# An early gelu on constants on ScalarE, and the ranking of one batch behind the first fc1 on TensorE

## The chip, the core and the metric

The kernel runs on one core of a Trainium2 chip. The metric is the device time of one execution in microseconds. A core has five engines with an instruction queue each: TensorE (PE in the rows; its weight loads are PEld), VectorE (DVE), ScalarE (ACT), GpSimd (POOL), and SyncE (SP), which issues most of the transfers. Each works through its queue in order, and they wait for each other by semaphores.

## What is computed

A transformer layer on x of 8 batches, 512 tokens and 128 channels, in float32: layer norm, causal attention with 16 heads of 8 channels, residual; then a second layer norm and a mixture of 8 experts, of which each token takes its two best, residual. From the reference, cut:

```python
x = x + attn(layernorm(x), W_qkv, b_qkv, W_proj, b_proj)   # causal softmax, 16 heads
xf = layernorm(x).reshape(-1, 128)
top_vals, top_idx = top_k(xf @ Wg, 2)
comb = einsum(one_hot(top_idx), softmax(top_vals)) * alpha
for e in range(8):
    a = gelu(layernorm_e(xf) @ fc1_w[e] + fc1_b[e], approximate=True)
    out = out + (a @ fc2_w[e] + fc2_b[e]) * comb[:, e:e + 1]
x = x + out
```

## The kernel before

**Attention** runs in 32 groups (8 batches, 4 heads each), of 11 units. For each unit TensorE forms the logits twice: pass 1 for the row maxima, pass 2 (24 units later, LAG) for the exponentials, which ScalarE takes (exp, into `probs`). GpSimd cuts `probs` to the causal part, TensorE multiplies it by v into `acc_bank`, ScalarE copies that out (`pv_out`, tile `oT`), SP stores it to DRAM (`o_store`). When a batch's four groups are stored, SP loads its outputs and its softmax sums back (`o_load`, tiles `onT` and `sums`), VectorE inverts the sums (`o_invert`), they go through DRAM once more (`o_spread`), and `proj` and the residual follow.

**Routing** of a batch b: `r_stats`, `r_agg`, `r_root` (GpSimd raises the variances to the power -0.5, tile `rstd_two`), `r_z` (VectorE makes `z`), `zT` and `gate` on TensorE, `r_top` (VectorE finds the two best experts, tile `sel`), `r_exp` (GpSimd, tile `second`), `r_comb` (VectorE, weights). `rank`: eight small matmuls over `sel` count for each token how many tokens ahead of it took the same expert; VectorE (`put_places`) makes row numbers of them (`pos`). `dispatch`: eight indirect scatters by GpSimd write the rows of z to each expert's region in `z_dram`.

**Expert tiles**: 39 tiles of 256 rows. SP loads the rows (`z_in`) and the expert's weights (`w_in`); TensorE turns the rows (`turn_z`), ScalarE scales them (`hdnT`), TensorE does fc1 (4 blocks, 8 matmul instructions), ScalarE gelu (`hidden`), TensorE fc2 into `acc_bank`, VectorE adds the bias (`yT`), TensorE turns back (`turn_y`), VectorE weighs (`y`), GpSimd scatters to `y_dram` (2 scatters a tile). The first 17 tiles need only the dispatch of batches 0 to 5; the rest wait for all eight. At the end SP loads `y_dram` and VectorE adds the pairs to x.

**What sets the order.** One list, `schedule`, is written at build time; each engine's queue is that list cut to the steps that concern it (`walk`). Attention is a loop over n; a step is placed at a number n by `at`, in ROUTE plus 44 for each batch, less SOONER. The loop ends at n = 383; what is placed later goes to `late`, and there the table LATE sets its place among the expert tiles: place 3 i lies behind fc1 of tile i, 3 i + 1 behind turn_z of tile i + 1 and turn_y of tile i - 1, 3 i + 2 behind fc2 of tile i; -1 lies ahead of the first tile.

The steps `xnT`, `q`, `k`, `v`, `maxT`, `proj`, `zT`, `gate` and `rank` share one PSUM bank, `misc`. When such a step is added, TensorE's part is put there, and the part of the engine that reads the bank is put in as a "read" later, at `read_misc()`: when the next such step is added, or at the start of the next place. For `rank` the reader is `put_places` on VectorE.

ScalarE's tables are loaded by an instruction of its own (ACT_TABLE_LOAD), which is put in ahead of the first function that the loaded table lacks. Exp, copy and identity are served by the table of the start; the first gelu needs another.

Of the kernel before, what the change touches and what calls it, by code (L numbers as in the profile page):

```python
# [10 lines left out]
ACT = mybir.ActivationFunctionType  # L11
AX = mybir.AxisListType

P = 128
# [13 lines left out]
UNITS = len(UNIT)  # L28
# [3 lines left out]
LAG = 24  # L32
# [14 lines left out]
BY_SCALAR = (("stack", 0, 0, 1, 0), ("stack", 0, 0, 2, 0), ("stack", 0, 1, 2, 0))  # L47
SOONER = {(6, "o_invert"): 8, (6, "o_spread"): 8, (6, "o_scale"): 8, (6, "proj"): 8, (6, "r_stats"): 8,
          (6, "r_agg"): 10, (6, "r_root"): 8, (6, "r_z"): 8, (6, "zT"): 3, (6, "gate"): 3,
          (6, "r_top"): 3, (6, "r_exp"): 3, (6, "r_copy"): 3, (6, "r_comb"): 6, (6, "rank"): 6}  # L50
TABLE = ("t_count", "t_span", "t_owner", "t_expert", "t_row")
SLOTS = 6
P_RING = 12
# [15 lines left out]
def build(nc, x, wqT, wkT, wvT, bq, bk, bv, wpT, bp, wg, alpha, wpack, out):  # L69
# [7 lines left out]
    G = B * NG  # L77
# [7 lines left out]
    def at(n, *stage):  # L85
        extra.setdefault(n, []).append(stage)
# [35 lines left out]
    for i in range(EARLIEST):  # L122
        at(FIRST_LOADS, "load", i)
    at(40, "init_rows")
    for i in range(2):
        for part in range(PARTS):
            at(1 + 3 * i + part, "stack", 0, i, part, 1)
# [90 lines left out]
    with ExitStack() as ctx:  # L218
        def sb(name, shape, dt=F32, life=ctx):
            return life.enter_context(nc.sbuf_tensor(name, shape, dt))  # L220
# [16 lines left out]
        minus_half = sb("minus_half", [P, 2, NT])  # L237
# [27 lines left out]
        var_two = sb("var_two", [P, 2, NT])  # L265
        rstd_two = sb("rstd_two", [P, 2, NT])
        ratio = sb("ratio", [P, NT])

        z = sb("z", [P, 2, 2, NT, ROW])
        zT = sb("zT", [P, T])  # L270
# [115 lines left out]
        def wait(eng, semaphore, value):  # L386
            if value > 0:
                eng.wait_ge(semaphore, value)
# [6 lines left out]
        def columns(n, slot):  # L395

            _, _, w, heads = unit_of(n)
            return slots[:, slot, 0:len(heads) * w].rearrange("p (h w) -> p h w", w=w)

        def probs_of(n):  # L400
            _, _, w, heads = unit_of(n)
            return probs[:, n % P_RING, 0:len(heads) * w].rearrange("p (h w) -> p h w", w=w)
# [12 lines left out]
        def wait_filled(eng, stage):  # L415
            wait(eng, s_fill, misc_no[stage] + 1)

        def projected(b, name):

            return slots[:, 0, :] if (name, b) == ("k", 0) else misc[:, :]  # L420
# [7 lines left out]
        def half(bank, i):  # L428
            return bank[:, TILE * (i % 2):TILE * (i % 2) + TILE]

        def aux(i, column):
            first = F + NK * C + column
            return w_in[:, i % W_RING, first:first + 1]
# [3 lines left out]
        def walk(handlers, fills_misc=False):  # L437

            for s in schedule:
                if s[0] == "read" and not fills_misc:  # L440
                    s = s[1]
                elif s[0] in MISC and not fills_misc:
                    continue
                if s[0] in handlers:
                    handlers[s[0]](*s[1:])
# [302 lines left out]
        @block.scalar  # L748
        def _(act):
            def copy_misc(stage, dst):  # L750
                wait_filled(act, stage)
                act.activation(dst, misc[:, :], ACT.Copy).then_inc(s_free, 1)

            def turn_xn(b):
                copy_misc(("xnT", b), xnT[:, :])

            def biased(b, i, name):
                wait_filled(act, (name, b))
                if b > 0:
                    wait(act, s_split[i], split_no[("split", b - 1, i, 3)] + 1)  # L760
                act.activation(qk32[:, i, :], projected(b, name), ACT.Identity, bias=bqk_s[:, i:i + 1]).then_inc(s_free, 1)

            def split(b, i, step):

                if step == 0 and b > 0:
                    for half in range(2):
                        act.wait_ge(s_stack[i][(b - 1) % 2][half], 16 * PRODUCTS * ((b - 1) // 2 + 1))
                if step == 0:
                    wait(act, s_free, misc_no[(("q", b), ("k", b))[i]] + 1)
                if step % 2 == 0:  # L770
                    wait(act, s_split[i], split_no[("split", b, i, step)])
                    act.activation(parts[:, i, step // 2, :], qk32[:, i, :], ACT.Copy).then_inc(s_split[i], 1)

            def stack_up(b, i, part, half):

                if ("stack", b, i, part, half) not in BY_SCALAR:
                    return
                wait(act, s_split[i], split_no[("split", b, i, PART_STEP[part])] + 1)
                act.wait_ge(s_zero[i][b], 1)
                for product in range(PRODUCTS):  # L780
                    if STACKED[i][product] == part:
                        rows = slice(product, product + ROW_STEP * (D - 1) + 1, ROW_STEP)
                        act.dma_start(stack[i][b % 2][rows, H // 2 * half:H // 2 * (half + 1), :],
                                      parts[P // 2 * half:P // 2 * (half + 1), i, part, :])\
                           .then_inc(s_stack[i][b % 2][half], 16)

            def pass2(n):
                slot = slot_no[("pass2", n)] % SLOTS
                wait(act, s_pass2, n + 1)
                if n >= P_RING:  # L790
                    old_g, old_u = divmod(n - P_RING, UNITS)
                    row = NT - UNIT[old_u][0]
                    wait(act, s_pv, NT * old_g + PV_ORDER.index(row) + 1)
                act.activation(probs_of(n), columns(n, slot), ACT.Exp, scale=SCALE).then_inc(s_exp, 1)  # L794

            def pv_out(g):
                wait(act, s_pv, NT * (g + 1))
                wait(act, s_ostore[g % 2], 16 * (g // 2))
                act.activation(oT[:, g % 2, :], acc_bank[:, :], ACT.Copy).then_inc(s_pvout, 1)

            def put_v(b):
                wait_filled(act, ("v", b))
                if b == 0:
                    act.wait_ge(s_vinit, 1)
                wait(act, s_pv, (b - 1) * NG * NT)
                act.activation(v1[:, b % 2, :, :, 0:D], misc[:, :].rearrange("p (n h d) -> p n h d", h=H, d=D), ACT.Copy)\
                   .then_inc(s_free, 1)

            def copy_z(b):
                wait(act, s_z, b + 1)  # L810
                act.activation(z[:, b % 2, 1, :, 0:C], z[:, b % 2, 0, :, 0:C], ACT.Copy).then_inc(s_copy, 1)

            def turn_z(i):
                wait(act, s_tz, i + 1)
                act.wait_ge(s_win[i % W_RING], 16 * (i // W_RING + 1))
                wait(act, s_h, NK * (i - 1))
                act.activation(hdnT[:, i % 2, :], half(slots[:, NK, :], i), ACT.Identity, scale=aux(i, 0), bias=aux(i, 1))\  # L817
                   .then_inc(s_hdn, 1)

            def fc1(i):  # L820
                wait(act, s_y, i - 1)
                for k in range(NK):
                    wait(act, s_h, NK * i + k + 1)
                    act.activation(hidden[:, i % 2, k, :], half(slots[:, k, :], i), ACT.Gelu_apprx_tanh, bias=aux(i, 2 + k))\  # L824
                       .then_inc(s_gelu, 1)

            walk({"xnT": turn_xn, "v": put_v, "q": lambda b: biased(b, 0, "q"), "k": lambda b: biased(b, 1, "k"),
                  "split": split, "stack": stack_up, "pass2": pass2, "pv_out": pv_out,
                  "zT": lambda b: copy_misc(("zT", b), zT[:, :]),
                  "r_copy": copy_z, "turn_z": turn_z, "fc1": fc1})  # L830


        @block.vector
        def _(dve):
# [22 lines left out]
            def aggregate(*_):  # L857
                mean_variance()
                dve.tensor_scalar(var_eps[:, :], mean_var[:, :, 1], EPS, None, ALU.add).then_inc(s_var, 1)
                variance_no[0] += 1  # L860
# [427 lines left out]
```

## Time and profile before

| | us |
|---|---|
| Median of 3 runs (558.22 to 559.41) | 558.31 |
| The profiled execution | 557.32 |
| Its span, from the first to the last instruction | 555.6 |
| TensorE busy | 477.6 (86%) |
| VectorE busy | 372.9 (67%) |
| GpSimd busy | 373.3 (67%) |
| ScalarE busy | 327.2 (59%) |

Attention fills the first 369 us, the expert tiles the rest to 532, the last sums and stores the remainder. The change lies where the two meet. Times in rows count from the span's start. A queue's name (SPq, POOLq) in place of an engine means its sequencer, which issues transfers. PEclk is the TensorE clock that was granted, as a share of 2.4 GHz; 0.50 is its lower level, 1.2 GHz.

### The profile page before, as it was taken

What the parts mean: (1) busy time and instruction counts of PE and PEld (TensorE: products, weight loads), DVE (VectorE), ACT (ScalarE), POOL (GpSimd) and SP (SyncE); (2) the same over time, 40 slices, a digit from 0 to 9 for tenths busy, and PEclk for the clock granted to TensorE, in tenths of its full rate; (3) what the DMA queues carried; (4) which work ended last, traced back from release to release, by engine and by line L of the source; (5) the groups of instructions that cost most, each with busy time, mean ns of one, the idle gap of its engine ahead of it and who ended that gap; (6) DMA issues with size and microseconds to landing.
All of it is one profiled execution on the core that took longest, in us unless ns stands there. A gap on an engine that the chain in (4) does not pass through costs nothing.

```text
span 555.6 us, 11819 instructions
## 1 busy us (share of the span) xinstructions
PE 477.6 (86%) x3278; PEld 283.9 (51%) x3310; DVE 372.9 (67%) x1318; ACT 327.2 (59%) x661; POOL 373.3 (67%) x719
## 2 busy tenths in 40 slices
PE   3379999998998898898898998789999999999910
PEld 1135343443443444444343443258888888888800
DVE  4588878889789889899988899653555222222225
ACT  2137786776676676675776765755555555555500
POOL 5956675586987887886896876857667745454420
PEclk9779999999999999999999999979999999999965
DMA  2323133133234223224223301268846976665049
GB/s 62 92 57 105 65 91 116 55 99 118 77 88 131 75 83 115 88 86 110 94 74 92 113 31 53 86 189 268 291 147 209 305 244 183 209 182 171 24 136 318
DMA packets 56022, 71.30 MB, mean 128 GB/s; under 512 B 11278, under 2 KB 42738, under 8 KB 55958
## 3 DMA queue, kind: packets, MB, share of 16 engines
q1 hardware_dynamic: 51126, 61.76, 36.7%
q0 software_dynamic: 4544, 8.54, 4.5%
q8 instruction: 27, 0.44, 0.3%
q14 instruction: 37, 0.30, 0.2%
q10 hardware_dynamic: 288, 0.26, 0.1%
HBM read 36.96 MB, written 21.40 MB: 105 GB/s over the span
## 4 chain that ended last, share of the span: by engine, by line
PE 52%; DVE 16%; POOL 10%; issue 10%; SPq 6%; DMA 4%; ACT 1%; ACTq 0%; POOLq 0%; another core or an unknown queue 0%; DVEq 0%
PE slots L722 12%; PE acc_bank L731 11%; PE slots L631 7%; PE acc_bank L663 6%; PE slots L648 5%; SPq L479 4%; POOL z_dram L1195 4%; POOL probs L1212 3%; DVE masked L917 3%; PE misc L599 3%; DVE row_max L911 2%; DVE z L870 2%; DMA y_in<-y_dram 2%; PE slots L714 1%; PE slots L739 1%
## 5 line engine op out<-in xcount | busy, mean ns | idle before, releaser
L794 ACT ACTIVATE probs<-slots 128x512 f32<-128x512 f32 (+1 forms) x352 | 185.5, 562 | 88.8 <-PE slots L648 82.9
L917 DVE CUSTOM_DVE_ANT_0 masked<-slots,causal_row 128x512 bf16<-128x512 f32 (+1 forms) x256 | 148.8, 615 | 20.6 <-PE slots L631 20.5
L631 PE MATMUL slots<-stack_k,stack_q 125*128 125x256 bf16 (+3 forms) x512 | 128.4, 307 | 22.8 <-DVE row_max L917 8.8
L1212 POOL TENSOR_SCALAR_AFFINE_SELECT probs<-probs 128x128 f32<-128x128 f32 (+2 forms) x352 | 115.9, 350 | 42.7 <-ACT probs L794 38.9
L648 PE MATMUL slots<-stack_q,stack_k 128*128 128x384 bf16 (+3 forms) x507 | 124.2, 300 | 3.1 <-DMA stack_q<-max_rows 2.9
L1242 POOL DMA_INDIRECT y_dram<-y,z_in x78 | 76.7, 983 | 59.3 <-DVE y L1086 42.7
L824 ACT ACTIVATE hidden<-slots,w_in 128x256 f32<-128x256 f32 x156 | 66.9, 474 | 67.4 <-PE slots L722 65.3
L663 PE MATMUL acc_bank<-probs,v 128*32 128x512 f32 (+3 forms) x1024 | 95.5, 446 | 3.0 <-POOL probs L1212 2.8
L631 PEld LDWEIGHTS slots<-stack_k,stack_q 125*128 125x128 bf16 x512 | 48.3, 100 | 96.4 <-DVE row_max L917 50.4
L1195 POOL DMA_INDIRECT z_dram<-z,pos x64 | 63.7, 995 | 33.5 <-DVE pos L1013 19.1
L722 PE MATMUL slots<-hdnT,w_in 128*128 128x256 f32 x312 | 75.3, 385 | 1.4 <-ACT hdnT L817 0.7
L731 PE MATMUL acc_bank<-hidden,w_in 128*128 128x256 f32 x312 | 74.1, 380 | 0.0
L911 DVE TENSOR_REDUCE row_max<-slots 128x2 f32<-128x512 f32 (+1 forms) x96 | 63.4, 689 | 13.8 <-PE slots L631 12.2
L722 PEld LDWEIGHTS slots<-hdnT,w_in 128*128 128x128 f32 x312 | 59.8, 193 | 10.0 <-issue 1.9
L648 PEld LDWEIGHTS slots<-stack_q,stack_k 128*128 128x128 bf16 x512 | 45.9, 98 | 27.0 <-issue 7.1
L731 PEld LDWEIGHTS acc_bank<-hidden,w_in 128*128 128x128 f32 x312 | 56.6, 191 | 6.0
L1086 DVE TENSOR_TENSOR y<-slots,z_in 128x256 f32<-128x256 f32 x39 | 16.6, 424 | 53.8 <-PE slots L739 53.8
L1080 DVE TENSOR_SCALAR yT<-acc_bank,w_in 128x256 f32<-128x256 f32 x39 | 18.8, 481 | 43.8 <-PE acc_bank L731 43.8
L663 PEld LDWEIGHTS acc_bank<-probs,v 128*32 128x32 f32 x1024 | 20.5, 108 | 36.6 <-POOL probs L1212 16.7
L817 ACT ACTIVATE hdnT<-slots,w_in 128x256 f32<-128x256 f32 x39 | 21.8, 558 | 2.9 <-PE slots L714 2.9
L917 DVE DVE_READ_ACCUMULATOR2_ANT row_max<- 128x1 f32 x256 | 20.7, 81 | 0.0
L627 PE MATMUL slots<-causal,ident_b 128*128 128x256 bf16 (+1 forms) x69 | 20.3, 294 | 0.4 <-DVE row_max L917 0.4
(156 smaller groups left out, 519.5 us busy)
## 6 DMA issues: line engine op xcount, KB each, us to landing
w_in<-in_wpack SPq DMA_DIRECT2D x39, 516.0 KB, 3.8
o_dram<-oT SPq DMA_DIRECT2D x32, 256.0 KB, 2.2
stack_k<-parts SPq DMA_DIRECT2D x95, 64.0 KB
stack_q<-parts SPq DMA_DIRECT2D x93, 64.0 KB
z_in<-z_dram SPq DMA_DIRECT2D x39, 132.0 KB, 4.1
y_in<-y_dram SPq DMA_DIRECT2D x8, 512.0 KB, 7.3
xt<-in_x SPq DMA_DIRECT2D x8, 256.0 KB, 3.7
onT<-o_dram SPq DMA_DIRECT2D x8, 256.0 KB
```

The costliest lines, as they stand in the source:

```text
L631: mm = pe.matmul(cols[:, i, :], q[0:K1, hh, blk * P:blk * P + P], k[0:K1, hh, 0:w], start=len(heads) == 1, stop=True, skip_group_check=True)
L648: mm = pe.matmul(cols[:, i, :], k[0:K2, hh, blk * P:blk * P + P], q[0:K2, hh, blk * P:T], start=True, stop=True)
L663: mm = pe.matmul(acc_bank[32 * h:32 * h + 32, row * P:T], v1[:, b % 2, row, HPG * hg + h, :], p, start=(row == 0), stop=(row == PV_ORDER[- ...
L722: pe.matmul(half(slots[:, k, :], i), weights(i)[:, k * P:k * P + P], hdnT[:, i % 2, :], start=True, stop=True)\
L731: mm = pe.matmul(half(acc_bank[:, :], i), weights(i)[:, F + k * C:F + k * C + C], hidden[:, i % 2, k, :], start=k == 0, stop=k == NK - 1)
L794: act.activation(probs_of(n), columns(n, slot), ACT.Exp, scale=SCALE).then_inc(s_exp, 1)
L824: act.activation(hidden[:, i % 2, k, :], half(slots[:, k, :], i), ACT.Gelu_apprx_tanh, bias=aux(i, 2 + k))\
L911: dve.tensor_reduce(largest, columns(n, slot), AX.X, ALU.max).then_inc(s_max, 1)
L917: dve.tensor_tensor_reduce(out=masked[:, n % MASKED, 0:w], in0=slots[:, slot, 0:w], in1=causal_row[:, T - w:T], scale=1.0, scalar=NEG, op0 ...
L1195: pool.indirect_dma_start(out=z_dram[:, :], out_offset=bass.IndirectOffsetOnAxis(ap=pos[:, b % 2, i:i + 1], axis=0), in_=z[:, b % 2, j, n, ...
L1212: pool.affine_select(out=diag, in_=diag, compare_op=ALU.is_ge, fill=0.0, base=0, pattern=[[0, len(heads)], [1, P]], channel_multiplier=-1) ...
L1242: pool.indirect_dma_start(out=y_dram[:, :], out_offset=bass.IndirectOffsetOnAxis(ap=z_in[:, i % Z_RING, n, ID:ID + 1].bitcast(U32), axis=0 ...
```

## The change

ScalarE runs one gelu, on a column of the constants in `minus_half`, into a new tile `unread_gelu` that nobody reads; it stands at n = 376, behind the last exp. The table load goes ahead of it. And SOONER for `rank` of batch 6 goes from 6 to 3: its number becomes 6 * 44 + 124 - 3 = 385 in place of 382, so it no longer falls into the loop and goes by LATE to place 0, behind fc1 of tile 0.

```diff
-          (6, "r_top"): 3, (6, "r_exp"): 3, (6, "r_copy"): 3, (6, "r_comb"): 6, (6, "rank"): 6}
+          (6, "r_top"): 3, (6, "r_exp"): 3, (6, "r_copy"): 3, (6, "r_comb"): 6, (6, "rank"): 3}
...
     at(40, "init_rows")
+    at(G * UNITS + LAG, "init_gelu")
...
+        unread_gelu = sb("unread_gelu", [P, 1])
...
+            def init_gelu():
+                act.activation(unread_gelu[:, :], minus_half[:, 0, 0:1], ACT.Gelu_apprx_tanh)
...
-                  "r_copy": copy_z, "turn_z": turn_z, "fc1": fc1})
+                  "r_copy": copy_z, "init_gelu": init_gelu, "turn_z": turn_z, "fc1": fc1})
```

TensorE at the end of attention, before (line numbers of the changed kernel are higher by 2 on TensorE, by 2 to 5 on the others); L663 is the last product with v, L698 to L704 the ranking of batch 6, L714 the turn of tile 0, L722 its fc1, L731 its fc2:

```order
L663 MATMUL acc_bank<-probs,v 32x128 x4
L698 MATMUL misc<-sel,tri_b 128x32
L700 MATMUL misc<-sel,ones_b 128x24
L700 MATMUL misc<-sel,ones_b 128x16
L700 MATMUL misc<-sel,ones_b 128x8
L704 MATMUL misc<-sel,ones_b 128x8 x4
L714 MATMUL slots<-ident,z_in 128x128 x2
L722 MATMUL slots<-hdnT,w_in 128x256 x4
L714 MATMUL slots<-ident,z_in 128x128 x2
L731 MATMUL acc_bank<-hidden,w_in 128x256 x4
```

The same place in the changed kernel:

```order
L665 MATMUL acc_bank<-probs,v 32x128 x4
L716 MATMUL slots<-ident,z_in 128x128 x2
L724 MATMUL slots<-hdnT,w_in 128x256 x4
L700 MATMUL misc<-sel,tri_b 128x32
L702 MATMUL misc<-sel,ones_b 128x24
L702 MATMUL misc<-sel,ones_b 128x16
L702 MATMUL misc<-sel,ones_b 128x8
L706 MATMUL misc<-sel,ones_b 128x8 x4
L716 MATMUL slots<-ident,z_in 128x128 x2
L733 MATMUL acc_bank<-hidden,w_in 128x256 x4
```

The ranking's eight matmuls moved from ahead of the first turn to behind the first fc1.

VectorE behind the weights of batch 6, before; place_of to pos is `put_places` of batch 6, RECIPROCAL is `o_invert` of batch 7, yT and y belong to tile 0:

```order
L999 TENSOR_TENSOR z<-alpha_of,gates 128x4
L1006 TENSOR_TENSOR place_of<-misc,base 128x32
L1008 TENSOR_TENSOR base<-misc,base 128x8
L1010 TENSOR_TENSOR by_place<-pick,place_of 128x32 x2
L1012 TENSOR_REDUCE pos_f<-by_place 128x8
L1013 CAST pos<-pos_f 128x8
L930 RECIPROCAL sums<-sums 128x64
L1080 TENSOR_SCALAR yT<-acc_bank,w_in 128x256
L1086 TENSOR_TENSOR y<-slots,z_in 128x256
```

And in the changed kernel:

```order
L1004 TENSOR_TENSOR z<-alpha_of,gates 128x4
L935 RECIPROCAL sums<-sums 128x64
L1011 TENSOR_TENSOR place_of<-misc,base 128x32
L1013 TENSOR_TENSOR base<-misc,base 128x8
L1015 TENSOR_TENSOR by_place<-pick,place_of 128x32 x2
L1017 TENSOR_REDUCE pos_f<-by_place 128x8
L1018 CAST pos<-pos_f 128x8
L1085 TENSOR_SCALAR yT<-acc_bank,w_in 128x256
L1091 TENSOR_TENSOR y<-slots,z_in 128x256
```

The reader of the ranking moved from ahead of the reciprocal to behind it. The queues of GpSimd and SP are as before.

ScalarE, before; z is the second copy of z of batch 6 (`r_copy`), oT the last copy of attention's output:

```order
L794 ACTIVATE probs<-slots 128x512 x2
L811 ACTIVATE z<-z 128x4x128
L799 ACTIVATE oT<-acc_bank 128x512
L817 ACTIVATE hdnT<-slots,w_in 128x256
L824 ACT_TABLE_LOAD
L824 ACTIVATE hidden<-slots,w_in 128x256 x4
```

And in the changed kernel:

```order
L796 ACTIVATE probs<-slots 128x512 x2
L813 ACTIVATE z<-z 128x4x128
L816 ACT_TABLE_LOAD
L816 ACTIVATE unread_gelu<-minus_half 128x1
L801 ACTIVATE oT<-acc_bank 128x512
L822 ACTIVATE hdnT<-slots,w_in 128x256
L829 ACTIVATE hidden<-slots,w_in 128x256 x4
```

The table load moved from between hdnT and the first gelu to ahead of the last oT.

## Rows read from the trace of the kernel before

**Rows 1.** Page: chain that ended last; transfers, with us from issue to landing.

```profile
PE 52%; DVE 16%; POOL 10%; issue 10%; SPq 6%; DMA 4%; ACT 1%; ACTq 0%; POOLq 0%; another core or an unknown queue 0%; DVEq 0%
...
o_dram<-oT SPq DMA_DIRECT2D x32, 256.0 KB, 2.2
```

**Rows 2.** Chain of waits, 340 to 412 us: start us, us, what.

```profile
369.91 0.20 DVE sel L983
...
370.24 0.18 PE misc L698
...
371.63 3.33 PE slots L722 x8
374.96 0.43 PE slots L714 x2
...
379.17 0.22 PE slots L739 x2
...
393.69 1.73 PE slots L722 x8
395.41 0.48 PE misc L585 x4
```

**Rows 3.** ScalarE in order: start, us, operation, [idle before, releaser].

```profile
366.63 0.68 ACT L811 ACTIVATE z<-z 128x512 f32<-128x512 f32 x1
369.16 0.60 ACT L799 ACTIVATE oT<-acc_bank 128x512 f32<-128x512 f32 x1 [1.85 <-PE acc_bank L663]
370.92 0.56 ACT L817 ACTIVATE hdnT<-slots,w_in 128x256 f32<-128x256 f32 x1 [1.17 <-PE slots L714]
371.50 1.28 ACT L824 ACT_TABLE_LOAD   x1
372.80 0.97 ACT L824 ACTIVATE hidden<-slots,w_in 128x256 f32<-128x256 f32 x2
```

**Rows 4.** VectorE in order of time, the same columns.

```profile
373.10 0.18 DVE L1006 TENSOR_TENSOR place_of<-misc,base 128x32 f32<-128x32 f32 x1
...
373.98 0.17 DVE L1013 CAST pos<-pos_f 128x8 uint32<-128x8 f32 x1
377.34 0.55 DVE L930 RECIPROCAL sums<-sums 128x64 f32<-128x64 f32 x1 [3.19 <-DMA sums<-o_dram]
377.81 0.39 DVE L1080 TENSOR_SCALAR yT<-acc_bank,w_in 128x256 f32<-128x256 f32 x1
...
393.91 1.21 DVE L870 TENSOR_SCALAR z<-xt,mean_var,rstd_two 128x128 f32<-128x128 f32 x4 [1.49 <-POOL rstd_two L1144]
```

**Rows 5.** SP's queue in order of time: start, us to issue.

```profile
368.20 1.91 SPq L501 DMA_DIRECT2D o_dram<-oT  x2
...
373.45 0.56 SPq L509 DMA_DIRECT2D onT<-o_dram  x1
374.06 0.58 SPq L510 DMA_DIRECT2D sums<-o_dram  x1
```

**Rows 6.** GpSimd in order of time.

```profile
374.43 1.03 POOL L1195 DMA_INDIRECT z_dram<-z,pos  x1 [2.62 <-DVE pos L1013]
...
383.35 0.96 POOL L1195 DMA_INDIRECT z_dram<-z,pos  x1 [0.30 <-issue]
384.62 1.00 POOL L1242 DMA_INDIRECT y_dram<-y,z_in  x1 [0.30 <-issue]
...
391.20 0.98 POOL L1242 DMA_INDIRECT y_dram<-y,z_in  x1 [0.30 <-issue]
392.18 1.70 POOL L1144 TENSOR_TENSOR rstd_two<-var_two,minus_half 128x8 f32<-128x8 f32 x1
...
397.56 0.98 POOL L1242 DMA_INDIRECT y_dram<-y,z_in  x1 [1.17 <-DVE y L1086]
```

**Rows 7.** Stretches: length, busy us of each engine, PEclk, DMA share, GB/s.

```profile
371.00:372.00 1.00, 0.37 (x2) 0.38 (x3) 0.96 (x2) 0.98 (x2) 0.82 (x1) 1.00 0.73 270
372.00:373.00 1.00, 1.00 (x4) 0.78 (x3) 0.86 (x7) 0.99 (x2) 0.00 (x0) 0.53 0.59 99
```

## Prediction

> **What bounds the kernel now.** I read the chain of waits first, then each engine in order of time around the place that the diff touches, and last the granted clock there. Over the whole span TensorE holds 52% of the chain, VectorE 16%, GpSimd 10% [rows 1]. So a time has to be read from the stage, which here is the passage from attention to the first expert tiles, 366 to 400 us.
>
> At its start the chain runs from VectorE's sel (369.91) to the ranking on TensorE (370.24) to the first fc1 (371.63) [rows 2]: TensorE waits for the choice of experts of batch 6 before it turns the first tile, although the turning doesn't need it. The eight matmuls of the first fc1 take 3.33 us, the same eight take 1.73 at 393.69 [rows 2]. The granted clock says why: 1.00 in 371 to 372, where TensorE was busy for 0.37 us, then 0.53 in the next microsecond [rows 7], a fall to the lower level (1.2 of 2.4 GHz) behind that gap.
>
> On ScalarE the last copy of attention's output (oT) waits 1.85 us for TensorE, and the gelu table load (1.28) stands between the first hdnT and the first gelu [rows 3].
>
> On VectorE, the five instructions that turn the ranking into positions run from 373.10 to 374.15. Behind them the reciprocal of the softmax sums of batch 7 sits idle for 3.19 us, until the sums come back from DRAM at 377.34 [rows 4].
>
> On GpSimd, dispatch of batch 6 starts at 374.43, 0.28 behind the positions, and then the queue is never empty: eight dispatch scatters, six scatters of y, and the power for batch 7's second layer norm (rstd_two) at 392.18 [rows 6]. VectorE waits 1.49 us for that power before it makes z of batch 7 [rows 4], and z is what TensorE turns at 395.41 [rows 2]. So in the trace GpSimd's late queue already ends the wait of VectorE there, and TensorE has only a sliver in hand: z is complete at 393.91 + 1.21 = 395.12, TensorE begins at 395.41, behind its fc1 (393.69 + 1.73). The slack is 0.29 us.
>
> **The change, part by part.**
>
> *Table load moved.* On ScalarE the copy of z ends at 366.63 + 0.68 = 367.31, and the next instruction waits until 369.16 [rows 3]. Into these 1.85 us come the load (1.28) and one gelu of a single column; no such instruction is in the trace, so its price lies between nothing and one hidden gelu of 256 columns (0.97 / 2 = 0.49). 1.28 + 0.49 = 1.77 still fits, with 0.08 over. I take it as hidden. If the cover were gone, oT would be late by as much, and all that follows from it with it, as a rival shows below. What the old place gives back is small: the first gelu began at 372.80 [rows 3], when at the lower clock the first of four fc1 blocks (3.33 / 4 = 0.83 behind 371.63, 372.46) was 0.34 old, and the later gelus wait for TensorE anyway.
>
> The Trainium skill, page "ScalarE: Activation LUTs", section "What ACT_TABLE_LOAD costs", counts a drain of about 1380 ns to the 1283 ns of the load, 2.66 us for a switch. The load's 1.28 agrees [rows 3]; the drain doesn't show, as the load starts 0.02 behind hdnT's end (370.92 + 0.56) and gelu 0.02 behind the load. By the page, 367.31 + 2.66 + 0.49 = 370.46, so oT would be 1.3 late and the time 565.8, the direction of the rival on oT.
>
> *Ranking behind the first fc1, TensorE.* The eight ranking matmuls cost the same in either place; with the turn behind them they take 0.68 us (370.24 to hdnT's start at 370.92) [rows 2, 3]. What changes is who waits: the first turn no longer needs sel, so it can run at 369.1, when the last probabilities product is done (that is what oT's start shows), if its tile has landed. The next limit is oT on ScalarE, done at 369.16 + 0.60 = 369.76, so hdnT starts 1.16 us earlier than 370.92, and fc1 near 370.5. With the gap that much shorter the clock may hold, which would give another 3.33 - 1.73 = 1.60 and, on the turn behind, 0.43 - 0.22 = 0.21. TensorE's possible gain: 1.16 to 2.97 us.
>
> *The reader of the ranking, VectorE.* This part decides. The ranking's reader is placed where the shared misc bank is next read, and with the ranking behind the first fc1 that is behind the reciprocal of batch 7: five instructions jump from ahead of the reciprocal to behind it, as the order of VectorE shows. The reciprocal can't go before the sums land. Their load is issued at 374.06, and it is tied to the store of oT, which SP's queue shows in 368.20 to 370.11 [rows 5]; neither moves as long as oT doesn't. So the reciprocal still starts at 377.34, the positions begin where yT began (377.81), and end 1.05 later, at 378.86 instead of 374.15: 4.71 us later. Bounds of this: the flight of the sums is 377.34 - 374.64 = 2.70; the median of the stores of oT lands in 2.2 [rows 1], so with GpSimd's scatters out of the way it could be 0.5 sooner; I allow as much later. I take none.
>
> *First price, yT.* yT of tile 0 moves behind the positions, from 377.81 to 378.86, done at 379.25, and TensorE's turn of it goes from 379.17 to about 379.3. So all that TensorE won is spent in waiting there, and it leaves this point 0.1 late. That alone would be no change.
>
> *Second price, GpSimd.* Dispatch starts 4.71 later, at 379.14. From 374.43 to 392.18 the queue had no wait but the 0.30 us between its instructions, so its length can't shrink: 8 dispatch scatters from 374.43 to 383.35, 6 of y from 384.62 to 391.20 [rows 6]. rstd_two starts at 396.89 in place of 392.18, VectorE's z at 398.62 and is done at 399.83. TensorE, ready at 395.5, waits to 399.83: 4.71 - 0.29 = **4.42 us** late. VectorE stands still for it as well, with yT of tile 4 behind z in its queue. Nothing gives this back later: by 397.56 GpSimd had caught up with VectorE (it waits 1.17 for y) [rows 6], so from there everything follows TensorE's tiles, and dispatch of batch 7, the second table and the late tiles all hang on results behind this point.
>
> *Third price, the clock.* TensorE idles for over 4 us ahead of 399.83 (or about 2.7, if the earlier wait for yT has already cost it a low stretch, which this wait then swallows). From oT's start (369.16) to the first fc1 (371.63) are 2.47 us, in which TensorE did 0.68 of work; some 1.8 us of idle were followed by the fall [rows 2, 3, 7]; so I expect one here. Its price goes by the one in the trace, 1.60 + 0.21 = **1.8 us**. Bounds: nothing, and twice that, 3.6.
>
> *Sum.* The profiled execution took 557.32 us around a span of 555.6. 557.32 + 4.42 + 1.81 = 563.5. The median of the runs shown, 558.31, lies 0.99 above it, and the forecast is made for the median: **564.5 us**.
>
> **The rivals.**
>
> *The clock holds.* The wait of GpSimd costs TensorE 4.42 and the matmuls behind it run at full clock: 562.7. For it: a clock that falls isn't certain for a gap of another shape. Against: this gap is longer than the one that cost 1.60 on the first fc1.
>
> *The clock stays low longer.* Twice the price: 566.3. For it: the gap is over twice as long. Against: the only stretch here ends with one fc1 and the turn behind it.
>
> *oT is late.* If load and gelu hold ScalarE past 369.16, oT, its store, the sums, the positions, dispatch and TensorE's restart all shift by the same amount. From the rows, with as much again as the load's 1.28 ahead of it, the end is 367.31 + 2.56 + 0.49 = 370.36, 1.2 late: 565.7. Against: the 0.02 us on both sides of the load in the trace.
>
> *Not slower.* The positions aren't held: the sums land so early that the reciprocal waits for nothing, and TensorE keeps its gain. The point is exact: with positions 0.29 late or less (by 374.44) z comes in time. Then the time is 557.32 - 1.16 - 1.81 + 0.99 = 555.3 with the clock held, 557.1 without. Against: the sums' load isn't even issued before 374.06, and the reciprocal and five instructions come after its flight.
>
> *No change.* The lateness of dispatch is swallowed: rstd_two isn't what z waits for. 558.3. Against: the 1.49 us that z waited for exactly this [rows 4].
>
> **How the numbers follow.** Forecast 0.62 (its own range 563.4 to 565.4, from the 0.5 us on the sums and the clock's price), clock holds 0.15, low clock longer 0.08, oT late 0.08, no change 0.04, not slower 0.03. A measurement of this kernel tells about 0.2% from no change, 1.1 us; all of the first four lie beyond it. So slower 0.93, same 0.04, faster 0.03. The range takes in the case without the clock (562.7, less 0.5 for the sums) and oT late with a bit: 562.0 to 566.4; outside are the two that aren't slower, part of the long low clock, and tails.
>
> **What the profile of the changed kernel would show.** ScalarE: the table load near 367.3, oT still at 369.2. TensorE: first fc1 near 370.5, at 1.73 or 3.33; then a wait for yT until 379.3. VectorE: reciprocal at 377.3 with a wait of about 4 us, positions behind it. GpSimd: idle from 372 to 379.1, rstd_two at 396.9. TensorE: a wait for z to 399.8, and after it a fall of the granted clock. I am wrong if the reciprocal runs well before 377, if z of batch 7 starts before 397, or if TensorE is busy between 396 and 399.

## The result, and the profile after

| | before | changed |
|---|---|---|
| median of 10 runs each, us | 557.79 | 562.59 |
| lowest to highest, us | 555.69 to 559.41 | 561.19 to 565.07 |
| profiled execution, us | 557.32 | 561.65 |
| its span, us | 555.6 | 559.8 |

The ratio is 1.0090, 95% interval 1.0071 to 1.0109: the change costs 5.0 us (4.0 to 6.1) of 557.79. The time lies in the range of the prediction and on the side that it forecast; the forecast of 564.5 is 1.9 above it, and the forecast's own narrower range, 563.4 to 565.4, lies above it too.

ScalarE in order of time (start, us, operation, idle before and releaser), the changed kernel:

```profile
365.98 0.68 ACT L813 ACTIVATE z<-z 128x512 f32<-128x512 f32 x1
366.68 1.28 ACT L816 ACT_TABLE_LOAD   x1
367.97 0.20 ACT L816 ACTIVATE unread_gelu<-minus_half 128x1 f32<-128x1 f32 x1
368.08 0.58 ACT L801 ACTIVATE oT<-acc_bank 128x512 f32<-128x512 f32 x1
368.56 0.56 ACT L822 ACTIVATE hdnT<-slots,w_in 128x256 f32<-128x256 f32 x1
369.97 1.77 ACT L829 ACTIVATE hidden<-slots,w_in 128x256 f32<-128x256 f32 x4 [0.85 <-PE slots L724]
```

The load is where z's copy has just ended, and hdnT and gelu no longer have it between them, as in [rows 3]. oT begins 1.08 us sooner than in [rows 3]. Single executions differ by that much at this place (368.71 and 370.00 in two of the kernels below), so I compare the times behind it both as they stand and counted from oT.

TensorE, the same columns:

```profile
366.81 1.16 PE L665 MATMUL acc_bank<-probs,v 128*32 128x384 f32 x20
367.90 0.44 PE L716 MATMUL slots<-ident,z_in 128*128 128x128 f32 x2
369.26 1.97 PE L724 MATMUL slots<-hdnT,w_in 128*128 128x256 f32 x8 [0.92 <-ACT hdnT L822]
371.06 0.18 PE L700 MATMUL misc<-sel,tri_b 128*128 128x32 bf16 x1
...
377.78 0.44 PE L741 MATMUL slots<-ident,yT 128*128 128x128 f32 x2 [2.43 <-DVE yT L1085]
```

The first fc1 comes 2.37 us sooner than in [rows 2], takes 1.97 in place of 3.33, and doesn't wait for sel. Nearly all of it has gone by the turn of yT at 377.78, in a wait of 2.43 for yT: counted from oT that turn is only 0.3 sooner than in [rows 2]. VectorE shows why:

```profile
375.88 0.55 DVE L935 RECIPROCAL sums<-sums 128x64 f32<-128x64 f32 x1 [3.81 <-DMA sums<-o_dram]
376.35 0.13 DVE L1011 TENSOR_TENSOR place_of<-misc,base 128x32 f32<-128x32 f32 x1
...
377.17 0.17 DVE L1018 CAST pos<-pos_f 128x8 uint32<-128x8 f32 x1
377.25 0.48 DVE L1085 TENSOR_SCALAR yT<-acc_bank,w_in 128x256 f32<-128x256 f32 x1
...
396.96 1.21 DVE L875 TENSOR_SCALAR z<-xt,mean_var,rstd_two 128x128 f32<-128x128 f32 x4 [5.71 <-POOL rstd_two L1149]
```

The positions, which ended ahead of the wait for the sums in [rows 4], now stand behind it, and yT behind them. GpSimd:

```profile
377.63 1.03 POOL L1200 DMA_INDIRECT z_dram<-z,pos  x1 [6.93 <-DVE pos L1018]
378.97 0.96 POOL L1200 DMA_INDIRECT z_dram<-z,pos  x1 [0.30 <-issue]
...
387.81 1.00 POOL L1247 DMA_INDIRECT y_dram<-y,z_in  x1 [0.30 <-issue]
...
394.25 0.98 POOL L1247 DMA_INDIRECT y_dram<-y,z_in  x1 [0.30 <-issue]
395.23 1.69 POOL L1149 TENSOR_TENSOR rstd_two<-var_two,minus_half 128x8 f32<-128x8 f32 x1
...
401.49 0.98 POOL L1247 DMA_INDIRECT y_dram<-y,z_in  x1 [2.05 <-DVE y L1091]
```

Dispatch begins 3.20 us later than in [rows 6], the power 3.05 later: between them the queue ran as before and passed the lateness on. The chain of waits behind it (start us, us, what):

```profile
395.23 1.70 POOL rstd_two L1149
...
398.32 1.08 PE misc L587 x4
399.40 0.43 PE slots L716 x2
399.83 0.43 PE slots L741 x2
400.25 2.24 PE acc_bank L733 x8
402.50 0.81 PE misc L692 x8
```

TensorE turns z of batch 7 at 398.32, 2.91 later than in [rows 2], and had waited 4.07 for it. The granted clock is the column ahead of the last two in these stretches (length, busy us of PE, PEld, DVE, ACT, POOL, PEclk, DMA share, GB/s):

```profile
378.00:379.00 1.00, 1.00 (x7) 0.90 (x6) 0.42 (x1) 0.00 (x0) 0.69 (x2) 1.00 0.01 1
...
396.00:397.00 1.00, 0.00 (x0) 0.00 (x0) 0.04 (x1) 0.00 (x0) 0.93 (x1) 1.00 0.01 0
397.00:398.00 1.00, 0.00 (x0) 0.00 (x0) 1.00 (x4) 0.00 (x0) 0.89 (x1) 0.88 0.00 0
398.00:399.00 1.00, 0.68 (x4) 0.71 (x5) 0.60 (x3) 0.00 (x0) 0.69 (x2) 0.50 0.16 66
...
401.00:402.00 1.00, 1.00 (x6) 0.90 (x5) 0.00 (x0) 0.01 (x1) 0.51 (x1) 0.92 0.98 395
```

At the end of the wait the clock falls to the lower level. The four groups ahead of L692 took 0.48, 0.22, 0.22 and 1.73 before and 1.08, 0.43, 0.43 and 2.24 now: 1.53 us more. At 403.31, the end of L692, the changed kernel is 4.45 behind (398.86 before), and the span ends 4.2 behind.

### The profile page after: what moved, and what is told of

The parts are those of the page before. It is cut to its first block, busy times and chain, and to the rows that moved or that the text cites. A ratio compares the mean times of both kernels' runs of the same rounds, so it can differ in the third digit from the quotient of the medians.

```text
span 559.8 us, 11820 instructions
## 1 busy us (share of the span) xinstructions
PE 477.7 (85%) x3278; PEld 284.1 (51%) x3310; DVE 372.3 (67%) x1318; ACT 327.2 (58%) x662; POOL 372.9 (67%) x719
## 4 chain that ended last, share of the span: by engine, by line
PE 48%; DVE 17%; POOL 11%; issue 10%; SPq 5%; DMA 4%; ACT 2%; ACTq 0%; POOLq 0%; another core or an unknown queue 0%; DVEq 0%
PE acc_bank L733 10%; PE slots L724 10%; PE slots L633 7%; PE acc_bank L665 6%; PE slots L650 5%; SPq L481 4%; POOL z_dram L1200 4%; POOL probs L1217 3%; DVE masked L922 3%; PE misc L601 3%; DVE row_max L916 2%; DVE z L875 2%; POOL y_dram L1247 2%; PE slots L741 1%; PE misc L587 1%
## 5 line engine op out<-in xcount | busy, mean ns | idle before, releaser
L724 PE MATMUL slots<-hdnT,w_in 128*128 128x256 f32 x312 | 73.9, 380 | 1.6 <-ACT hdnT L822 0.9
```

The lines of the kernel that those rows point to most:

```text
L724: pe.matmul(half(slots[:, k, :], i), weights(i)[:, k * P:k * P + P], hdnT[:, i % 2, :], start=True, stop=True)\
```

## The experiments

Each ratio is against the kernel before, run on the same chip in the same rounds.

**The two halves of the change.** e1_gelu_only has the early gelu and leaves the ranking at `(6, "rank"): 6`:

> The kernel before with the early gelu alone; the ranking stays ahead of the first turn. Theory (the loss comes from the reader of the ranking, which the ranking's move put behind the reciprocal on VectorE): same as before, -0.3 to +0.1 us; the table load lies in the gap ahead of oT, the first gelu follows the first fc1 block by 0.3 us sooner, everything behind waits for TensorE as before. Rival (the load holds oT, and with it the store, the sums and all that follows): slower by 0.5 us or more, oT starting that much behind the last product with v.

Measured: 0.9984 [0.9969, 1.0000], 556.55 against 557.37. In its trace load and gelu end with time over, as oT still waits for TensorE:

```profile
366.67 1.28 ACT L816 ACT_TABLE_LOAD   x1
367.96 0.20 ACT L816 ACTIVATE unread_gelu<-minus_half 128x1 f32<-128x1 f32 x1
368.71 0.60 ACT L801 ACTIVATE oT<-acc_bank 128x512 f32<-128x512 f32 x1 [0.55 <-PE acc_bank L665]
```

The gelu isn't what costs; the 0.9 us that it may gain, more than the 0.3 expected, lie at the edge of what this can tell. e2_rank_only is the other half:

```diff
-          ... (6, "r_comb"): 6, (6, "rank"): 6}
+          ... (6, "r_comb"): 6, (6, "rank"): 3}
```

> The kernel before with the ranking of batch 6 behind the first fc1, without the early gelu; the table load stays ahead of the first gelu. Theory (reader behind the reciprocal): all of the loss, +4.3 to +5.3 us against before; positions at about 377.3, z of batch 7 at about 397. Rival (the load in its new place has a part in the loss): clearly less than the changed kernel's +4.8.

Measured: 1.0108 [1.0082, 1.0133], 563.14. The whole loss is here. It is larger than expected, though the interval takes in the changed kernel's. Positions end at 378.20, the power starts at 396.09, and TensorE has the same waits for yT (2.3) and z (4.1).

**The reader's place.** e3_reader_ahead is the changed kernel with the ranking's reader alone put back ahead of the reciprocal:

```diff
+    reader = ("read", ("rank", 6))
+    schedule.remove(reader)
+    schedule.insert(schedule.index(("o_invert", 7)), reader)
```

> The changed kernel with one step moved in VectorE's queue: the five instructions that read the ranking stand ahead of the reciprocal again. TensorE and ScalarE as in the changed kernel. Theory (reader behind the reciprocal, then GpSimd's late queue): the loss is gone, -0.5 to +0.3 us against before; positions near 373, TensorE's early start is spent in waits for yT of tile 0 (still behind the reciprocal) and for z of batch 7 (0.3 us sooner at most); if one of these waits brings the clock down, up to +1.5. Rival (TensorE's wait for yT of tile 0 is the loss): that wait stays within 1 us of the changed kernel's 2.4 us, so +3 or more remains.

Measured: 0.9996 [0.9978, 1.0013], 557.50. The loss is gone. TensorE's waits from 366 to 420 (line, waited for: us in total, times, longest):

```profile
PE slots L745 <- DVE yT L1089: 1.3, 1, 1.3
PE slots L728 <- ACT hdnT L826: 0.9, 1, 0.9
PE misc L684 <- issue: 0.9, 1, 0.9
```

No wait for z is left. The first fc1 keeps its early start and full clock, and still nothing is won, since yT of tile 0 stands behind the reciprocal (1.3), and the projection of batch 7 (387.50) comes too soon for its input, which VectorE finishes at 387.40 (0.9).

e4_reader_behind_alone is the kernel before with only that reader moved, to `schedule.index(("o_invert", 7)) + 1`:

> The kernel before with one step moved in VectorE's queue: the five instructions that read the ranking stand behind the reciprocal. The ranking itself stays ahead of the first turn on TensorE, and there is no early gelu. Theory (reader behind the reciprocal): the whole loss, +4.3 to +5.5 us against before, with TensorE waiting over 3 us for z of batch 7 and the clock falling behind it. Rival (TensorE's new order and its wait for yT of tile 0 are the loss): TensorE is busy until 379 here and waits under 0.3 us for yT, so +0.3 at most.

Measured: 1.0128 [1.0101, 1.0155], 565.08: +7.1, above the 4.3 to 5.5 expected. TensorE waits only 0.58 for yT here (its first fc1 is late and slow, as before) and 4.07 for z, so the wait for yT isn't the loss. The miss in size shows in the chain behind z:

```profile
399.57 1.09 PE misc L589 x4
400.66 0.43 PE slots L718 x2
401.08 0.43 PE slots L743 x2
401.51 3.41 PE acc_bank L735 x8
404.92 1.05 PE misc L694 x8
```

The turn is 4.16 late (395.41 before), and these five groups take 6.41 where they took 3.45: the clock stayed low until past 405 and cost 2.96, twice as much as in the changed kernel. 4.16 + 2.96 = 7.12. Counted from oT, which began 0.69 sooner here than in [rows 3], it is 4.85 + 2.96 = 7.8, and the medians differ by 7.7: either way the low clock is the larger part of the miss.

**GpSimd's queue as the carrier.** e6_power_ahead is the changed kernel with the power of batch 7 ahead of the y scatters of tiles 0 to 2:

```diff
+    power = ("r_root", 7)
+    schedule.remove(power)
+    schedule.insert(schedule.index(("turn_y", 0)), power)
```

> The changed kernel with one step moved in GpSimd's queue: the power for batch 7's second layer norm stands ahead of the six scatters of y of tiles 0 to 2 instead of behind them. Theory (GpSimd's queue carries the lateness): z of batch 7 starts near 393 instead of 397 and TensorE doesn't wait for it; but 12 scatters of y then stand ahead of the power for the gates of batch 7 (second), so the wait moves there, to yT of tile 7, and only some 1 us is won: +3 to +4.5 against before. Rival (the lateness doesn't come from GpSimd's queue): z stays at 397 and the time at +4.8.

Measured: 1.0124 [1.0101, 1.0148], 564.82: +6.9, on the wrong side of the expectation. The wait for z went, but GpSimd takes its queue in order, and the power now waits for its own input with the scatters behind it. GpSimd, in order of time:

```profile
392.37 1.67 POOL L1153 TENSOR_TENSOR rstd_two<-var_two,minus_half 128x8 f32<-128x8 f32 x1 [4.89 <-DVE var_two L875]
...
409.48 1.06 POOL L1160 TENSOR_TENSOR second<-euler,diff 128x4 f32<-128x4 f32 x1
```

The next power, second, is 4.84 later than before (404.64), about as much as those 4.89, and the softmax weights of batch 7 with it; VectorE has yT of tile 7 queued behind these, and TensorE waits 4.4 for that and turns it at 413.84, 4.82 later than before. The clock falls behind that wait too: it is 0.50 from 413 to 419, and fc2 takes 3.62 there in place of 1.89. So the wait moved on, as expected, and a low stretch came behind it, which the expectation hadn't counted. e7_powers_ahead moves both powers:

```diff
+    for power, tile in (("r_root", 0), ("r_exp", 3)):
+        schedule.remove((power, 7))
+        schedule.insert(schedule.index(("turn_y", tile)), (power, 7))
```

> The changed kernel with two steps moved in GpSimd's queue: the power for the second layer norm of batch 7 ahead of the scatters of y of tile 0, and that for its gates ahead of those of tile 3. The positions of batch 6 and its dispatch stay as late as in the changed kernel. Theory (GpSimd's queue carries the lateness from dispatch to z): z near 393, second not late, nearly all of the loss gone, -0.5 to +1 against before although dispatch is still 3 to 4 us late. Rival (late positions cost in some other way, by transfers or by the ranking's bank): +3 or more remains.

Measured: 1.0013 [0.9994, 1.0032], 558.44. Positions are as late as in the changed kernel (377.36), dispatch too (377.65), but second comes at 401.80 and TensorE waits for yT of tile 0 (2.4) and for hdnT (0.8), nothing else up to 420. In this execution the clock fell behind the wait for yT (0.50 from 379 to 381). Late dispatch alone costs little, 0.7 us (-0.3 to 1.8) with that low stretch in it; it costs through the two powers queued behind it.

**The clock.** e5_filler and e9_fillers_both keep TensorE busy with matmuls that nobody reads; e5 has 16 ahead of the wait for z, e9 fewer there and some ahead of the first wait for yT:

```diff
+FILL_Y, FILL_Z = 16, 10
...
                 claim(("zT", b))
+                if b == B - 1:
+                    for n in range(FILL_Z):
+                        pe.matmul(misc[:, :], ident_b[:, :], causal[:, :, :], start=True, stop=True)
                 wait(pe, s_z, b + 1)
...
+                if i == 0:
+                    for n in range(FILL_Y):
+                        pe.matmul(half(slots[:, NK + 1, :], 1), ident_b[:, :], causal[:, 0:2, :], start=True, stop=True)
                 wait(pe, s_yT, i + 1)
```

> The changed kernel, and TensorE does 16 matmuls of 128x512 bf16 whose result nobody reads into the free misc bank while it waits for z of batch 7 (some 3.5 us of work in a wait of 4.1). Theory (the clock that falls behind that wait is a part of the loss): z comes when it came, the clock holds, and the eight instructions of the turns and of fc2 behind it take their full-clock times; 1.5 us less than the changed kernel, +3.3 to +3.8 against before. Rival (the fall of the clock is only a sign of the wait and costs nothing that isn't waited for later anyway): +4.8 as the changed kernel, the gain swallowed at the next wait, that for yT of tile 7.

Measured: 1.0083 [1.0058, 1.0108], 562.17. It tells nothing: here the clock fell already behind the wait for yT, TensorE reached the fillers late, and they outlasted the wait (z was turned at 401.81).

> The changed kernel with work that nobody reads in both of TensorE's waits, shorter than either: 16 matmuls of 256 columns (1.7 us) ahead of the turn of yT of tile 0, where 2.0 to 2.4 us were waited, and 10 of 512 columns (2.2 us) ahead of the turn of z of batch 7, where 4.1 were waited. Theory (the fall of the clock behind the wait is part of the loss): the granted clock holds at 1.00 from 369 to 410, z is turned when it comes, and turn to fc2 behind it take 2.65 us in place of 4.2: 1.5 us less than the changed kernel in this comparison, +3 to +4 against before. Rival (the fall costs nothing of its own): the same as the changed kernel, +4.5 to +6.

Measured: 1.0057 [1.0042, 1.0072], 561.33, against 562.77 for e11 below, on the same chip: 1.4 us less by the medians, 1.8 by the ratios (the intervals touch at 1.0072, but the slowest execution of e9, 561.72, is below the fastest of e11, 561.78). Chain of waits behind z:

```profile
399.24 0.66 PE misc L588 x4
399.89 0.22 PE slots L720 x2
400.11 0.22 PE slots L748 x2
400.33 1.73 PE acc_bank L737 x8
402.06 0.81 PE misc L696 x8
```

The restart is no earlier, and the matmuls take what they took before the change: the clock was 1.00 in all stretches from 375 to 384 and from 396 to 405. The low clock is a price of its own, of about the size that the trace showed (1.53).

e11_changed_again is the changed kernel itself:

> The changed kernel itself, for the comparison of the two fillers on one chip. Every theory: +4.5 to +6 us against before. Its clock may fall behind the wait for yT of tile 0, behind the one for z, or behind both, as the executions of other kernels with these waits showed; wherever it falls ahead of z, the wait for z should be shorter by what was lost.

Measured: 1.0089 [1.0072, 1.0106], 562.77. Two of its stretches, columns as above:

```profile
378.00:381.00 3.00, 2.83 (x8) 2.38 (x9) 0.54 (x2) 0.00 (x0) 2.37 (x3) 0.50 0.59 162
...
399.00:402.00 3.00, 3.00 (x13) 2.71 (x12) 0.43 (x2) 1.57 (x3) 0.95 (x2) 0.53 0.63 197
```

In this execution the clock fell behind the wait for yT as well. The slower first tiles then left a shorter wait for z (2.55 in place of 4.07), so the first fall cost nothing more, as the prediction's third price allowed.

**Batch 7 later.** e8_batch7_later is the changed kernel with the steps of batch 7 moved back among the expert tiles: `o_invert` three places, all that follow six, so that the reader, dispatch of batch 6 and yT of tile 0 stand ahead of the reciprocal:

```diff
-            7: {"o_load": -1, "o_invert": 0, "o_spread": 2, "o_scale": 8, "proj": 10, "r_stats": 11, "r_agg": 11, "r_root": 11,
+            7: {"o_load": -1, "o_invert": 3, "o_spread": 8, "o_scale": 14, "proj": 16, "r_stats": 17, "r_agg": 17, "r_root": 17,
...
```

> The changed kernel, with the steps of batch 7 behind its sums (spread, scale, projection, norm, routing, dispatch, second table) two expert tiles later in all queues, and its reciprocal one tile later, behind yT of tile 0; so the reader of the ranking stands ahead of the reciprocal again. Theory: TensorE keeps its early start (1.2 us) and the clock (1.8 us), as neither yT, the projection nor z is waited for: -2 to -3 us against before. Rival (GpSimd's queue or the loads of the tiles end the waits a little later): -0.5 to +0.5, a wait for the rows of a tile or for z in place of the one removed.

Measured: 0.9949 [0.9931, 0.9968], 554.40 against 557.38: 2.9 us faster than before the change, and so 7.9 faster than the changed kernel (2.9 + 5.0). TensorE's waits from 366 to 420:

```profile
PE slots L724 <- ACT hdnT L822: 0.8, 1, 0.8
PE slots L716 <- DMA z_in<-z_dram: 0.5, 1, 0.5
```

The early start of the first fc1 is kept, and the granted clock is 1.00 from 369 to 381 and from 396 to 405. e10_later_alone makes that move on the kernel before:

> The kernel before with batch 7's steps two expert tiles later as in e8, without the early gelu and with the ranking ahead of the first turn. Theory (the early start and the held clock come from the ranking's move, and batch 7's place only lets TensorE keep them): the first fc1 at the lower clock as before, no wait removed; -0.5 to +0.3 us against before. Rival (what e8 won comes from batch 7's later steps themselves): -2 us or more.

Measured: 0.9980 [0.9967, 0.9992], 557.01 against 558.06: 1.1 us, more than expected, and no wait that it removed shows in its trace: TensorE still waits 1.1 for sel, and its first fc1 takes 3.42 at the lower clock. The rival's 2 us aren't reached. The ranking behind fc1 with its reader put back won nothing (e3), the later batch 7 alone 1.1; most of the 2.9 of e8 needs both. e12_later_no_gelu is e8 without the early gelu:

> e8 without the early gelu: the ranking behind the first fc1, batch 7's steps two tiles later, the table load back between the first hdnT and the first gelu. Theory (at full clock too the load is covered, since ranking and second turn stand between the first fc1 and its fc2: in the run with the ranking alone the first gelu began at 371.46 and fc2 had no wait at 372.55): within 0.3 us of e8, -2.5 to -3.3 against before. Rival (the early gelu is worth its 1.28 us once nothing else is waited for): -1.2 to -2.

Measured: 0.9973 [0.9954, 0.9991], 556.30 against 557.61: 1.5 us faster, short of the theory's range and inside the rival's, though the interval overlaps with that of e8, on another chip. At the place in question the trace goes with the theory: the load stands between hdnT and gelu again (371.07 to 372.35), and fc2 still follows the second turn without a wait, since ranking and turn fill the time. A part of the difference lies elsewhere, in attention, ahead of the gelu. There VectorE takes the difference of the two best gate values of each batch (`diff`). Its eight instructions in e8, then in e12, with the shortest, median and longest in ns:

```profile
L979 DVE TENSOR_TENSOR diff<-top x8: 151/152/157, 123.1 to 405.9; 128x4 f32<-128x4 f32 x8
L974 DVE TENSOR_TENSOR diff<-top x8: 151/238/320, 123.3 to 407.3; 128x4 f32<-128x4 f32 x8
```

In the profiles of all five kernels without the early gelu (before, e2, e4, e10, e12) it takes 0.32 us in one to five of the batches, and attention is 0.2 longer there (11.70 in place of 11.50 from one oT to the next); in the nine with the gelu it never takes over 0.16. In e12 that happened four times. So the edit that brings the gelu seems to do something to attention as well, which the order of the instructions doesn't show. Which part of the edit does it, and what the gelu is worth in all, stays open.

## Why the forecast came out high

**The reader behind the reciprocal: as predicted, its size 0.4 too large.** e3 takes the loss away by moving the reader alone, e4 makes it by moving the reader alone. The step that missed is "the reciprocal still starts at 377.34 ... 4.71 us later". From oT's start to the reciprocal were 8.18 us before (369.16 to 377.34) and are 7.80 now (368.08 to 375.88), so counted from oT the sums came 0.38 sooner. SP issued their load 4.17 behind oT in place of 4.90, and the flight behind that issue was 3.63 in place of 3.28. The positions end 4.27 later than before, counted from oT. The 0.38 are within what executions differ by: in the profiles of the kernels that leave batch 7 in its place, from oT's start to the reciprocal are 7.46 (e1) to 8.67 us (e4). Why oT began 1.08 sooner isn't explained by any run here; one slow `diff` in the trace of before (see e12) makes 0.2 of it. The five instructions of the reader are six in the rows, as by_place is two; nothing hangs on it.

**First price, yT: as predicted.** TensorE's early start went into a wait for yT (2.43). e3 adds that moving the reader back doesn't save it: the sums' own path takes it.

**Second price, GpSimd's queue: as predicted.** Counted from oT, dispatch is 4.28 late, the power 4.13 and TensorE's restart 3.99, where the term was 4.42 = 4.71 - 0.29; the 0.43 between are the 0.4 of the sums. e7 shows that the queue is the carrier, and e6 that the power behind it (second) costs as much when it is the one that comes late.

**Third price, the clock: as predicted, 1.53 in place of 1.81.** It fell behind the wait for z, and e9 buys it back. The bounds, nothing to 3.6, were not too wide: e4 shows 2.96 behind an equal wait.

**The early gelu: hidden, by less than I thought.** The cover was "these 1.85 us"; in the profiled execution from z's end to oT were 1.42, and load and gelu needed 1.37 of them. They just fit, and in this execution only because the gelu cost 0.09 (to the next instruction) where I had allowed 0.49. oT may have been late by 0.04: it began 0.11 behind the end of the last product (367.97), and 0.07 behind it before (369.16 and 369.09). In the eight other profiles with the early gelu the cover was 1.56 to 2.99. The Trainium skill, page "ScalarE: Activation LUTs", section "What ACT_TABLE_LOAD costs", counts about 1380 ns of drain to a load; no drain shows in this trace either: 0.02 from z's end to the load, 0.01 from the load's end to gelu.

**The sum.** The forecast of +6.2 stood against +5.0. Counted from oT the changed kernel is 3.99 + 1.54 = 5.5 behind at 403.31, so 0.7 of the difference are the two terms above. The rest, 0.5, is no more than single executions differ. It may also be the early gelu, to which the prediction gave nothing in the sum: three pairs of runs that differ by it alone point the same way, e1 against before (0.9), the changed kernel against e2 (5.0 against 6.0) and e8 against e12 (2.9 against 1.5), each at the edge of what the times can tell. The distance of the medians, 564.5 to 562.59, has another 0.5 in it, because the kernel before ran at 557.79 in these rounds, not 558.31.

The number alone would have pointed at another case: 562.59 is next to the 562.7 of the rival "the clock holds". The trace rules that rival out, as the clock was 0.50 from 398 to 401; that its time came out is luck. All three signs of being wrong seem to be there as the times stand: the reciprocal at 375.88, 1.1 ahead of 377, z just ahead of 397 at 396.96, TensorE busy from 398.32. Counted from oT they are 376.96, 398.04 and 399.40, and none is met; they were set in times from a start that moves between executions.

## What to carry to other kernels

When a step moves on one engine, look where its reader lands on another: here TensorE's order improved, and VectorE's reader fell behind an instruction that waits for DRAM. Follow the lateness along in-order queues that are never empty, as they pass it on whole, and see what else stands in them before moving one instruction ahead: it waits with all the rest behind it. A start that is won is only kept if the next fixed wait behind it moves too, as e8 shows.

## What the runs showed of the hardware that I had not expected

A gelu of one column takes 0.20 us and holds up the next instruction by 0.09, so here the table was loaded early for little more than the load (1.28).

The same kernel lost its clock at different waits. Behind a wait of 2.43 us TensorE ran at full clock in the profile after (1.00 in 378 to 379), behind one of 2.46 at the lower level in e11. In two other kernels the shorter wait was the one with the fall: after 2.25 in e2 the clock held, after 2.09 in e6 it fell. After 4.07 us of idle the low stretch cost 1.53 in the changed kernel and 2.96 in e4. What decides between them, these runs don't show.
